# Cross-attention scores from a weight product: Wq and Wk folded before x, with new instruction orders

### What is the reference?

```python
def xattn(q_in, k_v, Wq, bq, Wk, bk, Wv, bv):      # q_in = layernorm(x) (256 x 256), k_v = ctx (4096 x 256)
    q = q_in @ Wq + bq
    k = k_v @ Wk + bk
    v = k_v @ Wv + bv
    sim = einsum('bid,bjd->bij', q, k) * 256 ** -0.5
    return einsum('bij,bjd->bid', softmax(sim), v)

x = x + xattn(layernorm(x), ctx, Wq, bq, Wk, bk, Wv, bv)
x = x + self_attn(layernorm(x), w_qkv, ln_w, w_proj)
x = x + ffn(layernorm(x), ...)       # ends in gelu(y @ next_w + next_b)
```

### Which lines change?

The weights are multiplied first: `fold_weights` forms the product of the centred Wq and Wk (256 x 257, the last column from bk), which needs no x, and `fold_x` takes x through that product once. Wq's rows are centred on the chip by ScalarE and VectorE, half each, which stands in for subtracting the mean of x. bq comes as a column of Wq, and `fold_biases` makes the bias terms, which VectorE adds (`scale_g` has a second operation). The row scale is spread by a product of ones with a diagonal matrix. Wk's load moves to the first place of the other load queue. The first output tile's `next_b` is added by VectorE (`add_next_bias`) where TensorE had multiplied it in. The orders on all engines, and the shares of VectorE and GpSimd in the low parts, are changed. The diff, cut to its core:

```diff
-        TURNED_LOW_POOL, ROWS_LOW_POOL = (2, 4, 5, 6, 7), (1, 2, 7, 5)
-        TURNED_LOW_DVE, ROWS_LOW_DVE = (1, 3), (3, 4, 6)
+        TURNED_LOW_POOL, ROWS_LOW_POOL = (1, 3, 4, 7), (2, 3, 4, 6, 7)
+        TURNED_LOW_DVE, ROWS_LOW_DVE = (2, 5, 6), (1, 5)
...
+            load_wk()
             load_x_rows()
             load_x_turned()
-            load_bq()
             load_turned(0)
...
+            def fold_weights(c):
+                pe.wait_ge(ld_wk, 16)
+                pe.wait_ge(wq_centred_act, 1)
+                pe.wait_ge(wq_centred_dve, 1)
+                for e in range(DC):
+                    last = mm(fold_bank[c][:, 0:DX], wq_sb[:, e, c * P:(c + 1) * P], wkT[:, e], start=(e == 0),
+                              stop=(e == DC - 1))
+                last.then_inc(fold_done, 1)
+
+            def fold_biases():
+                pe.wait_ge(ld_wk, 16)
                 pe.wait_ge(ld_wq, 16)
+                for d in range(DC + 1):
+                    for e in range(DC):
+                        left = wkT[:, e, d * P:(d + 1) * P] if d < DC else wkT[:, e, D:DX].to_broadcast([P, P])
+                        last = mm(bias_bank[:, d:d + 1], left, wq_sb[:, e, D:DX], start=(e == 0), stop=(e == DC - 1))
+                last.then_inc(biases_done, 1)
+
+            def fold_x(c):
                 pe.wait_ge(ld_xT, 16)
+                pe.wait_ge((folded_act, folded_dve)[c], 1)
+                for d in range(DC):
+                    last = mm(g_bank[d][:, 0:TOK], fold_sb[:, c, d * P:(d + 1) * P], xT[:, c], start=(c == 0),
+                              stop=(c == DC - 1))
...
+            def bias_scores():
...
+                        last = mm(prep_bank[:, t:t + 1], xT[:, c, t * P:(t + 1) * P], fold_sb[:, c, D:DX], start=(c == 0),
+                                  stop=(c == DC - 1))
...
             def spread_rstds():
-                pe.wait_ge(rstd_row_ready, 1)
-                mm(spread_bank[:, 0:TOK], ones_row[0:1, :], rstd_row[0:1, :], start=True, stop=True).then_inc(rstd_all_done, 1)
+                pe.wait_ge(warm_ready, 3)
+                pe.wait_ge(diagonal_ready, 1)
+                mm(spread_bank[:, 0:TOK], ones_sq[:], diagonal[:], start=True, stop=True).then_inc(rstd_all_done, 1)
...
-            minus_sums()
-            project_x(0)
-            turn_stats()
-            turn_rstds()
-            project_x(1)
-            centre_q(0)
-            centre_q(1)
+            fold_biases()
+            fold_weights(0)
+            fold_weights(1)
+            fold_x(0)
+            fold_x(1)
             spread_rstds()
-            fold_k(0)
-            fold_k(1)
             bias_scores()
             scores_high(0)
...
             scores_high(7)
+            scores_low(7)
             weigh(1, 0)
-            scores_low(7)
             weigh(1, 1)
...
+            turn_max(1)
             weigh(3, 0)
             weigh(3, 1)
-            turn_max(1)
...
-            next_bias(0)
...
+            finish(0)
             turn_h(1, 1)
-            second(0, 0, 1)
-            second(0, 1, 0)
             second(1, 0, 0)
-            second(0, 1, 1)
             second(1, 0, 1)
             second(1, 1, 0)
-            turn_y(0)
             second(1, 1, 1)
-            finish(0)
+            next_bias(1)
             turn_y(1)
-            next_bias(1)
             finish(1)
...
+            def centre_wq():        # ScalarE
+                act.wait_ge(ld_wq, 16)
+                A(wq_junk[:], wq_sb[:, 0, 0:D], ACT.Copy, scale=-1.0 / D, accum_out=wq_mean[:, 0:1]).then_inc(act_order, 1)
+                act.wait_ge(act_order, 1)
+                A(wq_sb[:, 0, 0:D], wq_sb[:, 0, 0:D], ACT.Identity, bias=wq_mean[:, 0:1]).then_inc(wq_centred_act, 1)
...
+            def centre_wq():        # VectorE
+                dve.wait_ge(ld_wq, 16)
+                mean = wq_mean[:, 1:2]
+                chain(V.tensor_reduce(mean, wq_sb[:, 1, 0:D], AX.X, ALU.add))
+                chain(V.tensor_scalar(mean, mean, 1.0 / D, None, ALU.mult))
+                V.tensor_scalar(wq_sb[:, 1, 0:D], wq_sb[:, 1, 0:D], mean, None, ALU.subtract).then_inc(wq_centred_dve, 1)
...
             def scale_g(d):
                 dve.wait_ge(g_done, d + 1)
                 dve.wait_ge(rstd_all_ready, 1)
-                V.tensor_tensor(g32[:, d], g_bank[d][:, 0:TOK], rstd_all[:], ALU.mult).then_inc(g32_ready, 1)
+                dve.wait_ge(biases_ready, 1)
+                chain(V.tensor_tensor(g32[:, d], g_bank[d][:, 0:TOK], rstd_all[:], ALU.mult))
+                V.tensor_scalar(g32[:, d], g32[:, d], g_bias[:, d:d + 1], None, ALU.add).then_inc(g32_ready, 1)
...
-            low_rows(6)
             column_max(1)
...
+            low_rows(5)
+            subtract(8)
...
+            add_next_bias(0)
+            add_out(0)
             bias2(1)
```

More of the change, by code:

```diff
@@ L208, in perceiver_block @@
         f2_bank, yT_bank, fin_bank = ([own(g, n) for g in range(EGN)] for n in (1, 2, 0))
-        ld_xT, ld_x, ld_wk, ld_wq, ld_bq, ld_bv, ld_b1, ld_b2, stored = (
-            sem(n) for n in ("ld_xT", "ld_x", "ld_wk", "ld_wq", "ld_bq", "ld_bv", "ld_b1", "ld_b2", "stored"))
+        ld_xT, ld_x, ld_wk, ld_wq, ld_bv, ld_b1, ld_b2, stored = (
+            sem(n) for n in ("ld_xT", "ld_x", "ld_wk", "ld_wq", "ld_bv", "ld_b1", "ld_b2", "stored"))
         ld_wv, ld_wproj, ld_wqkv, ld_attnw, ld_nextw = (
@@ L220, in perceiver_block @@
             sem(n) for n in ("warm_ready", "xres_ready", "masks_ready", "lnw_ready"))
[L221 to L225, removed]
+        stats_ready, rstd_ready, wq_centred_act, wq_centred_dve, fold_done, folded_act, folded_dve, act_order = (
+            sem(n) for n in ("stats_ready", "rstd_ready", "wq_centred_act", "wq_centred_dve", "fold_done", "folded_act",
+                             "folded_dve", "act_order"))
+        biases_done, biases_ready, g_done, qbk_done, qbk_ready = (
+            sem(n) for n in ("biases_done", "biases_ready", "g_done", "qbk_done", "qbk_ready"))
         g32_ready = sem("g32_ready")
@@ L234, in perceiver_block @@
                              "diagonal_ready", "spread_done"))
-        shift_all_ready, fade_ready, p_ready, rstd_row_done, rstd_row_ready, rstd_all_done, rstd_all_ready = (
-            sem(n) for n in ("shift_all_ready", "fade_ready", "p_ready", "rstd_row_done", "rstd_row_ready",
-                             "rstd_all_done", "rstd_all_ready"))
+        shift_all_ready, fade_ready, p_ready, rstd_all_done, rstd_all_ready = (
+            sem(n) for n in ("shift_all_ready", "fade_ready", "p_ready", "rstd_all_done", "rstd_all_ready"))
         cH_ready, ones_col_ready = sem("cH_ready"), sem("ones_col_ready")
@@ L298, in perceiver_block @@
             sem(n) for n in ("f1_done", "f1_biased", "hT_done", "hT_ready", "f2_done", "f2_ready"))
-        yT_done, yT_ready, fin_done, fin_gelu, out_ready = (
-            sem(n) for n in ("yT_done", "yT_ready", "fin_done", "fin_gelu", "out_ready"))
+        yT_done, yT_ready, fin_done, fin_biased, fin_gelu, out_ready = (
+            sem(n) for n in ("yT_done", "yT_ready", "fin_done", "fin_biased", "fin_gelu", "out_ready"))
         block = whole.enter_context(nc.Block())
@@ L364, in load_x_turned, with load_wk @@
                 sp.dma_start(xT[:].rearrange("p c i -> p (c i)"), x_turned).then_inc(ld_xT, 16)
-            def load_bq():
-                sp.dma_start(row_pair[1:2, :], row(xbq)).then_inc(ld_bq, 16)
+            def load_wk():
+                sp.dma_start(wkT[:].rearrange("p c n -> p (c n)"), wk_turned).then_inc(ld_wk, 16)
             def load_vectors():
@@ L379, in load_next_b @@
             def load_next_b():
-                sp.dma_start(nextb_sb[:], row(next_b)).then_inc(ld_nextw, 16)
+                sp.dma_start(nextb_sb[:], next_b_rows).then_inc(ld_nextw, 16)
             def load_b1(g):
@@ L516, in _ @@
             x_rstd()
-            low_turned(2)
-            low_rows(1)
+            low_turned(1)
+            low_turned(3)
             low_rows(2)
             low_turned(4)
-            low_turned(5)
-            low_turned(6)
+            low_rows(3)
+            low_rows(4)
+            clear_v()
             low_turned(7)
+            low_rows(6)
             low_rows(7)
-            clear_v()
-            low_rows(5)
+            ln_power(0)
             k_power(0)
             q_power(0)
-            ln_power(0)
+            k_power(1)
             ln_power(1)
-            k_power(1)
             q_power(1)
@@ L548, in _ @@
             warm(bank[5], 12)
-            def project_x(e):
-                pe.wait_ge(ld_wq, 16)
-                pe.wait_ge(ld_xT, 16)
[L553 to L561, removed]
@@ L577, in fold_k @@
[L577 to L592, removed]
-                last.then_inc(qbk_done, 1)
@@ new lines, in fold_biases @@
+            def fold_biases():
+                pe.wait_ge(ld_wk, 16)
+                pe.wait_ge(ld_wq, 16)
+                for d in range(DC + 1):
```

(228 more changed lines are left out.)

101 lines of the change are left out of this document (33 added, 68 removed).

### What did one profiled run look like?

The page is one execution under the profiler, slowest core; times in us unless marked ns, Lnnn a source line. Parts: engine busy times, 40 slices in busy tenths (PEclk is TensorE's granted clock), DMA queues, the critical chain, the costliest instruction groups (busy, mean ns, idle before and its releaser), DMA issues.

```text
span 115.5 us, 2468 instructions
## 1 busy us (share of the span) xinstructions
PE 109.0 (94%) x926; PEld 85.1 (74%) x926; DVE 75.9 (66%) x194; ACT 58.9 (51%) x102; POOL 31.3 (27%) x34
## 2 busy tenths in 40 slices
PE   5999999999999999979999999989988999999990
PEld 2346989999999799959999988778776253276450
DVE  3441783658999999999979958876876443401231
ACT  4118566779559995757984564266165110050010
POOL 6120745889501839900000041120020200000000
PEclk9999999999999999999999999999999999999998
DMA  1999999938957089660799999999999900000002
GB/s 35 393 410 402 352 334 382 391 126 304 380 181 273 7 258 383 176 275 6 221 380 423 420 422 416 431 420 426 413 416 416 373 21 0 0 0 6 0 11 80
DMA packets 8734, 29.90 MB, mean 259 GB/s; under 512 B 914, under 2 KB 2580, under 8 KB 7700
## 3 DMA queue, kind: packets, MB, share of 16 engines
q1 hardware_dynamic: 8436, 29.24, 66.1%
q10 hardware_dynamic: 288, 0.53, 1.2%
HBM read 29.50 MB, written 0.26 MB: 258 GB/s over the span
## 4 chain that ended last, share of the span: by engine, by line
PE 74%; DVE 15%; ACT 5%; issue 4%; DVEq 0%; ACTq 0%
PE psum L692 13%; PE psum L541 7%; PE psum L854 6%; PE psum L875 6%; PE psum L619 4%; PE psum L545 4%; PE psum L623 4%; PE psum L641 3%; PE psum L629 3%; DVE wide_a L1531 3%; DVE head_max L1527 2%; PE psum L812 2%; PE psum L896 2%; PE psum L837 2%; PE psum L554 2%
## 5 line engine op out<-in xcount | busy, mean ns | idle before, releaser
L483 POOL TENSOR_TENSOR t_hl<-raw_turned,t_hl 128x1024 fp32r<-128x1024 f32 x5 | 12.6, 2533 | 12.9 <-ACT t_hl L1057 12.9
L501 POOL TENSOR_TENSOR root<-base,neg_half 128x1 f32<-128x1 f32 (+1 forms) x8 | 4.6, 585 | 38.5 <-DVE base L1488 21.8
L619 PE MATMUL psum<-gH,t_hl 128*128 128x256 f32 x56 | 11.6, 289 | 0.2 <-issue 0.2
L623 PE MATMUL psum<-gL,t_hl 128*128 128x256 f32 x56 | 11.3, 283 | 0.0
L1369 DVE TENSOR_TENSOR block_max<-psum,block_max 128x512 f32<-128x512 f32 x12 | 8.3, 690 | 3.1 <-ACT sc_first L1092 2.4
L692 PE MATMUL psum<-c_last,pH 128*128 128x258 f32 (+1 forms) x64 | 9.7, 289 | 0.0
L619 PEld LDWEIGHTS psum<-gH,t_hl 128*128 128x128 f32 x56 | 8.8, 191 | 0.7 <-issue 0.6
L623 PEld LDWEIGHTS psum<-gL,t_hl 128*128 128x128 f32 x56 | 8.7, 192 | 0.0
L692 PEld LDWEIGHTS psum<-c_last,pH 128*128 128x128 f32 x64 | 8.5, 189 | 0.1
L641 PE MATMUL psum<-gH,t_hl 128*128 128x256 f32 x56 | 8.1, 287 | 0.0
L854 PE MATMUL psum<-w_slots,xaT 128*32 128x512 f32 x64 | 7.9, 598 | 0.0
(11 more groups left out here) (189 smaller groups left out, 242.5 us busy)
## 6 DMA issues: line engine op xcount, KB each, us to landing
w_slots<-in_L_ffn_w SPq DMA_DIRECT2D x16, 1024.0 KB, 9.9
raw_turned<-in_ctx_turned SPq DMA_DIRECT2D x7, 512.0 KB, 6.9
raw_ctx<-in_ctx_rows SPq DMA_DIRECT2D x7, 512.0 KB, 6.1
w_slots<-in_b_rows SPq DMA_DIRECT2D x2, 512.0 KB, 14.7
wqkv_sb<-in_weights SPq DMA_DIRECT2D x1, 768.0 KB, 5.7
t<-in_ctx_turned SPq DMA_DIRECT2D x1, 512.0 KB, 6.1
c<-in_ctx_rows SPq DMA_DIRECT2D x1, 512.0 KB, 8.7
wkT<-in_wk_turned ACTq DMA_DIRECT2D x1, 257.0 KB, 4.6
```

Of the source, the lines that this page charges most:

```text
L483: nc.gpsimd.tensor_tensor(tL[:, k % T_RING], rawT[:, k % RAW_RING], tH[:, k % T_RING].bitcast(F32), ALU.subtract).then_inc(turned_low_pool, 1)
L619: mm(S_bank[k % 2][:, b], tH[:, k % T_RING, c, b * P:(b + 1) * P], gH[:, c], start=(b % 2 == 0 and c == 0), stop=False, skip_group_check=True)
L623: mm(S_bank[k % 2][:, b], tH[:, k % T_RING, c, b * P:(b + 1) * P], gL[:, c], start=False, stop=False, skip_group_check=True)
```

### How long did it take before?

| | before |
|---|---|
| time, median of 3 runs (range) | 117.52 us (116.5 to 117.64) |
| profiled execution: its own time, its span | 117.27 us, 115.5 us |
| busy PE / PEld / DVE / ACT / POOL | 94% / 74% / 66% / 51% / 27% |
| share of the chain that ended last | PE 74%, DVE 15%, ACT 5%, issue 4% |
| moved by DMA | 29.90 MB |
| granted clock of TensorE, mean | 0.997 |

### Did it help?

New time over old: 1.026, so slower.

| | before | after |
|---|---|---|
| time, median | 117.11 us (4 runs) | 119.84 us (4 runs, 119.73 to 121.16) |
| ratio to before | | 1.026, interval 1.021 to 1.031 |
| profiled execution: its own time, its span | 117.27 us, 115.5 us | 121.16 us, 119.4 us |
| busy PE / DVE | 109.0 us / 75.9 us | 108.6 us / 86.1 us |
| granted clock of TensorE, mean | 0.997 | 0.986 |

The change makes the kernel slower by 2.6%. The execution with the trace shown here is the longest of the four; the other three had spans of 118.0 to 118.1 us and a mean granted clock of 0.976 to 0.977, so the trace shows the kinds of loss, and the single amounts can differ from run to run.

What follows compares the result with a forecast made beforehand. TensorE was taken to bound the kernel, busy 109.0 of 115.5 us. Gains of 1.0 us in the prologue, up to 0.7 at the second group's maximum and 0.62 in the feed-forward, together about 2.3, gave 115.2 us, between 113.2 and 117.6.

Steps and rivals of the forecast that it cites:

- a hole of 0.5 us for TensorE: Prologue: the spread scale, copied and taken through two VectorE operations before the scores, only partly hidden by 0.79 us of products.
- The prologue's sum: Prologue: TensorE's products fall from 8.24 us to 6.75, 1.5 less; with 0.5 us allowed for a hole, 1.0 us gained.
- the eight wide products: New prologue: eight products of the wide kind, priced at 4.24 us from 1.06 us for two in the kernel before.
- The sum of the gains: Whole kernel: prologue 1.0 us, VectorE's moved low part up to 0.7, one row product 0.62; together about 2.3 us.
- a low part of VectorE: Context chunk: VectorE's 1.14 us low part moves from ahead of the second group's maximum to after it, closing up to 0.7 us.
- one row product fewer: Feed-forward: the row product for the last bias leaves TensorE, 0.62 us.
- The way to be slower that was named: Chunk 7's low scores wait for GpSimd's 2.53 us low part; with 1.2 us more holes, about 119 us; slower by over 1%: 0.12.

### Why was the prediction wrong?

The prediction forecast a gain of 2.3 us, to 115.2; the kernel took 119.84.

**The main cause.** Several VectorE operations on SBUF were held until a GpSimd operation beside them had ended, at two places, and the two together account for the loss: with both of them freed the kernel took 114.98 us instead of 119.84.

The first place is the prologue. With GpSimd's first operation made to wait for the two new diagonals, and nothing else changed, the kernel took 117.81 us; the diagonals took 0.48 us instead of 2.62. The second is the score stage. The masks, setup operations of VectorE that the kernel before made in its prologue, had been moved there by the change: their cast of 128x128 elements took 2.06 us (0.23 in the prologue), and two low parts 2.73 and 2.98 us (1.22 where nothing held them). With the masks moved back to the prologue as well, the time fell by a further 2.8 us, to 114.98. Part of this is the masks' own 0.9 us, which left the score stage with them; how much is not settled. With the masks moved back and no wait added, two executions took 117.0 and 117.2 us and two 114.9 and 115.1; in the one of these that was traced, the diagonals happened to come ahead of GpSimd and were free as well.

In the trace of the changed kernel (the execution of 121.16 us) VectorE's maxima, which are read from PSUM and are not held, came late behind the held operations, TensorE stood for 1.1 us ahead of chunk 3, and then ran that chunk at the lower clock, 4.60 us instead of 3.02.

**The step that failed.** The prediction priced the new VectorE operations of the prologue as a hole of 0.5 us for TensorE, and gave the other VectorE operations that the change moved, the masks among them, no price, as if their durations did not depend on what GpSimd does at that time. In the changed kernel TensorE stood for 1.6 us for the diagonals and 0.7 us for the scaled g, 2.3 us in all, and for 1.1 us more behind the masks; with the diagonals free it stood for 0.9 to 1.2 us in the prologue, still more than the 0.5 allowed.

**The prologue's sum: right where the diagonals are free, in part by luck.** It was forecast to shrink from 8.24 us to 7.25, hole included. With the diagonals and the masks free it took 7.08 us, from the end of the products of zeros at 6.54 to the scores at 13.62. But the eight wide products took 3.58 us and not 4.24, while the hole was 0.9 us and not 0.5, so two errors met. The products in that kernel:

```profile
7.93 1.84 PE psum L554 x8
9.78 1.74 PE psum L571 x8
```

**The sum of the gains: nearly right, where both places are free.** 2.3 us were forecast. The spans of the two kernels with the masks moved back, as traced, were 113.7 and 113.2 us against 115.5 before, 1.8 to 2.3 us less, and their times 115.5 and 114.9. The scores began 0.7 and 1.3 us earlier than before; 0.25 us of the 1.3 came with the products of zeros, which ended at 5.84 us in that execution and at 6.09 before, and is luck. From there to the reduction of the second group's maximum, behind which a low part of VectorE had been moved, it was 0.75 us less (up to 0.7 forecast), though other orders had changed there too. The first line is of the kernel before, the second of the one with diagonals and masks free:

```profile
46.71 0.68 DVE L1374 TENSOR_REDUCE own_max<-psum 128x2 f32<-128x512 f32 x1
...
45.25 0.68 DVE L1360 TENSOR_REDUCE own_max<-psum 128x2 f32<-128x512 f32 x1
```

From there to the end it was 0.3 us less, where one row product fewer was to give 0.6. The new prologue with the orders of before brought nothing: five executions took 117.0 to 117.9 us (ratio 1.002) and five 119.0 to 119.5. In the traced one of the first five a bias operation was held for 1.2 us, and a try to free it made GpSimd hold other operations (120.29 us). So the gain belongs to the prologue and the new orders together, and their shares are not settled.

**The way to be slower that was named: it did not happen.** The low scores of chunk 7 were to wait for GpSimd's low part. In the changed kernel they followed the high scores at 44.75 us without a wait, since GpSimd had ended that part at 43.6. GpSimd did cost time, but by holding VectorE, and not by being late itself.

**What stays open.** Why the clock fell in chunk 3. It fell after a hole of 1.1 us there, but in the trace of the kernel with free diagonals it did not fall after a hole of 1.33 us at the same place; three products of zeros, which filled 0.6 of the 1.6 us ahead of the scores, did not bring it back. What the clock cost in the executions without a trace is open as well: with free diagonals alone one execution took 117.62 us at a mean granted clock of 0.974 and another 117.82 at 1.000.

### What carries over to other kernels?

Where an order is changed, lay VectorE's operations on SBUF beside GpSimd's in time, those too that the change is not about: a small scaling or cast there can cost the rest of GpSimd's operation. Put such operations where GpSimd is idle, or let GpSimd wait a moment; a wait added to GpSimd made this kernel 2.0 us faster. But a wait only moves GpSimd's operation, so look at what it then lies beside: the same kind of wait in another order left TensorE standing for 1.7 us.

### What did the runs show of the hardware?

Two VectorE operations of 128x2 elements took 4.38 us together beside two GpSimd operations that followed one another, each to the end of one of these, and 0.35 us together where GpSimd was idle; the hold shows in the trace as busy time of VectorE, not as a wait. Not every operation is held. A maximum that reads PSUM took its 0.70 us at such times too. In the changed kernel, beside a GpSimd operation that ran from 24.08 to 26.77, a reduction over 128x512 elements in SBUF took 0.67 us and two scalings of 128x1 elements 0.34 us together, as they did where GpSimd was idle:

```profile
24.46 0.67 DVE L1436 TENSOR_REDUCE w_mean<-wv_sb 128x2 f32<-128x512 f32 x1
...
25.17 0.34 DVE L1438 TENSOR_SCALAR wv_sb<-w_mean 128x1 f32<-128x1 f32 x2
...
24.08 2.69 POOL L480 TENSOR_TENSOR t_hl<-raw_turned,t_hl 128x1024 fp32r<-128x1024 f32 x1 [0.62 <-ACT t_hl L1031]
```

Whichever operation comes first seems to keep the other out: a GpSimd operation begun 0.57 us after a VectorE operation of 1.22 us took 2.71 us instead of 2.20. The trace of the kernel before has such a pair already: a GpSimd low part begun at 12.20 us, 0.63 us after a VectorE one of 1.22 us, took 2.79 us, and 2.41 at 22.86 us where it ran without one.
